# Turning the routed tiles on TensorE instead of VectorE in a gated cross-attention and mixture-of-experts kernel

### What is the reference?

```python
E, TOPK, H, I, NSH = (8, 2, 256, 640, 2)
topk_w, topk_i = jax.lax.top_k(jax.nn.sigmoid(xt @ w_router.T), TOPK)
...
gate = jax.nn.silu(jnp.einsum('th,eih->tei', xt, wg))
up = jnp.einsum('th,eih->tei', xt, wu)
expert_out = jnp.einsum('tei,ehi->teh', gate * up, wd)
out = jnp.einsum('te,teh->th', comb, expert_out)
...
x = x + jnp.tanh(g_ffn[0]) * (out + shared)
```

### What was edited?

A tile is loaded by one DMA in its natural layout, rows of 264 elements. TensorE turns it with two transposes into the PSUM bank `ps_t`, between gate chunk 0 of one tile and the down projection of the one before, one tile ahead; ScalarE copies the bank to `tile_t` between the tanh of chunk 0 and the ring fill. The VectorE transpose goes, as does the host's permutation of the gate and up weights.

```diff
@@ sync: load_tile
-                for a in range(QUADRANTS):
-                    sp.dma_start(tile_in[a * QUADRANT:(a + 1) * QUADRANT, slot, 0:D].rearrange("i (c e) -> i c e", c=QUADRANTS),
-                                 src[:, a * D // QUADRANTS:(a + 1) * D // QUADRANTS].rearrange("(c i) e -> i c e", c=QUADRANTS)
-                                 ).then_inc(r_ld[slot], 16)
-                sp.dma_start(tile_in[:, slot, D:ROW], src[:, D:ROW]).then_inc(r_ld[slot], 16)
+                sp.dma_start(tile_in[:, slot, :], slots[bass.ds(row, P), :]).then_inc(r_ld[slot], 16)
@@ tensor
+            def turn_in(q, r):
+                j = SLOTS_IN * q + r
+                pe.wait_ge(r_ld[r % SLOTS_IN], 16 * (q + r // SLOTS_IN + 1))
+                if not isinstance(j, int) or j >= 1:
+                    pe.wait_ge(r_xtc, j)
+                for k in range(KC):
+                    mm = pe.transpose(ps_t[:, k * P:(k + 1) * P], tile_in[:, r % SLOTS_IN, k * P:(k + 1) * P], ident)
+                mm.then_inc(r_xt, 1)
...
-                    pe.wait_ge(r_turned, j + 1)
+                    pe.wait_ge(r_xtc, j + 1)
...
                     gate_chunk(q, r, 0)
+                if inner or s + 1 < SLOT_TILES:
+                    turn_in(q, r + 1)
                 if inner or s >= 1:
                     down_tile(q, r - 1)
...
             pe.wait_ge(table_ready, 1)
+            turn_in(0, 0)
             shared_down(3, 1, 1)
@@ scalar
+            def copy_in(q, r):
+                act.wait_ge(r_xt, SLOTS_IN * q + r + 1)
+                act.activation(tile_t[:, r % 2, :, :].rearrange("p a b -> p (a b)"), ps_t[:, 0:D], ACT.Copy).then_inc(r_xtc, 1)
...
                     tanh_chunk(s, 0)
+                if inner or s + 1 < SLOT_TILES:
+                    copy_in(q, r + 1)
                 if inner or s + WEIGHTS_AHEAD < SLOT_TILES:
                     fill_ring(q, r + WEIGHTS_AHEAD)
...
             fill_ring(0, 0)
+            copy_in(0, 0)
             fill_ring(0, 1)
@@ vector
-                if n < B - 1:
-                    save_base(n, ps_y[:, :, n % PAIR, :])
-            def turn_tile(q, r):
-                j = SLOTS_IN * q + r
-                dve.wait_ge(r_ld[r % SLOTS_IN], LOADS_IN * (q + r // SLOTS_IN + 1))
-                if not isinstance(j, int) or j >= 2:
-                    dve.wait_ge(r_gu, 3 * (j - 1))
-                dve.transpose(out=tile_t[:, r % 2, :, :].rearrange("p k (c i) -> p c k i", c=QUADRANTS),
-                              in_=tile_in[:, r % SLOTS_IN, 0:D].rearrange("p (c k j) -> p c k j", c=QUADRANTS, k=KC)
-                              ).then_inc(r_turned, 1)
+                save_base(n, ps_y[:, :, n % PAIR, :])
...
-                if inner or s + 1 < SLOT_TILES:
-                    turn_tile(q, r + 1)
...
-            turn_tile(0, 0)
-            save_base(B - 1, ps_y[:, :, (B - 1) % PAIR, :])
@@ host
-        "w_routed": np.concatenate(all_rows(by_quadrant(L0_ffn_wg), by_quadrant(L0_ffn_wu), L0_ffn_wd), -1),
+        "w_routed": np.concatenate(all_rows(L0_ffn_wg, L0_ffn_wu, L0_ffn_wd), -1),
```

More of the change, by code:

```diff
@@ L55 @@
 SLOTS_IN = 6
-QUADRANT = 32
-QUADRANTS = P // QUADRANT
-LOADS_IN = 16 * (QUADRANTS + 1)
 RING = 3
@@ L274, in build @@
         r_ld = [sem(f"r_ld{i}") for i in range(SLOTS_IN)]
-        r_turned, r_add = sem("r_turned"), sem("r_add")
+        r_xt, r_xtc, r_add = sem("r_xt"), sem("r_xtc"), sem("r_add")
         router_exp = sb("router_exp", [P, BT, E])
@@ L364, in load_tile @@
                 row = sp.value_load(row_i[0:1, bass.ds(j, 1)], min_val=0, max_val=REGION * REGIONS - P)
-                src = slots[bass.ds(row, P), :]
-                for a in range(QUADRANTS):
-                    sp.dma_start(tile_in[a * QUADRANT:(a + 1) * QUADRANT, slot, 0:D].rearrange("i (c e) -> i c e", c=QUADRANTS),
-                                 src[:, a * D // QUADRANTS:(a + 1) * D // QUADRANTS].rearrange("(c i) e -> i c e", c=QUADRANTS)
-                                 ).then_inc(r_ld[slot], 16)
-                sp.dma_start(tile_in[:, slot, D:ROW], src[:, D:ROW]).then_inc(r_ld[slot], 16)
+                sp.dma_start(tile_in[:, slot, :], slots[bass.ds(row, P), :]).then_inc(r_ld[slot], 16)
             sp.wait_ge(x_norm_ready, HV * B)
@@ L1375, in gate_up_rows @@
         return np.concatenate(cols, -1)
-    def by_quadrant(w):
-        w = np.asarray(w)
-        n = w.shape[0]
-        return w.reshape(n, I, QUADRANTS, KC, QUADRANT).transpose(0, 1, 3, 2, 4).reshape(n, I, D)
     def down_rows(down):
```

### What did one profiled run look like?

One profiled execution on the slowest core, in us unless ns is written; L12 is line 12 of the kernel. 1 busy time (PEld: TensorE's weight loads), 2 busy tenths in 40 slices (PEclk: granted clock), 3 DMA queues, 4 the chain that ended last, 5 costly groups with the idle time before them and its releaser, 6 DMA issues.

```text
span 417.5 us, 8098 instructions
## 1 busy us (share of the span) xinstructions
PE 369.5 (89%) x2668; PEld 321.7 (77%) x2669; DVE 252.3 (60%) x831; ACT 217.8 (52%) x512; POOL 92.0 (22%) x102
## 2 busy tenths in 40 slices
PE   5987675785998999999993899999999999999990
PEld 4655454564877888788882789999999999999980
DVE  1898979999977988765740432444544444444430
ACT  4699899987677666402100244545455454554310
POOL 6641600001000100017175000122121212212121
PEclk9999898989999999999998699999999999999996
DMA  6149488615032000003899913232323323232121
GB/s 180 35 184 414 168 285 319 259 68 203 2 112 93 0 2 27 0 3 116 312 418 430 401 34 66 32 46 40 39 40 40 47 36 42 42 40 27 25 25 13
DMA packets 30387, 48.69 MB, mean 117 GB/s; under 512 B 19424, under 2 KB 26640, under 8 KB 27408
## 3 DMA queue, kind: packets, MB, share of 16 engines
q1 hardware_dynamic: 24448, 40.80, 27.9%
q0 software_dynamic: 4464, 6.26, 8.5%
q10 hardware_dynamic: 1440, 1.18, 0.9%
HBM read 39.46 MB, written 8.77 MB: 116 GB/s over the span
## 4 chain that ended last, share of the span: by engine, by line
PE 76%; ACT 8%; DVE 8%; another core or an unknown queue 4%; issue 1%; DMA 1%; POOL 0%; ACTq 0%; POOLq 0%; DVEq 0%
PE ps_c L787 20%; PE ps_o L805 12%; PE ps_c L651 12%; PE ps_n L787 5%; PE ps_pt L658 5%; PE ps_pt L568 5%; PE ps_n L651 4%; ACT weights L889 4%; PE ps_o L583 3%; DVE weights L1076 3%; PE ps_f L557 2%; PE ps_n L658 2%; DVE weights L1092 2%; ACT weights L895 2%
## 5 line engine op out<-in xcount | busy, mean ns | idle before, releaser
L787 PE MATMUL ps_c<-tile_t,weights 128*128 128x128 f32 x736 | 89.5, 275 | 0.0
L787 PEld LDWEIGHTS ps_c<-tile_t,weights 128*128 128x128 f32 x736 | 87.6, 192 | 1.2
L1142 DVE SCALAR_TENSOR_TENSOR gate_silu<-gate_tanh,ps_c 128x256 f32<-128x256 f32 x76 | 31.9, 420 | 80.8 <-ACT gate_tanh L989 41.9
L481 POOL DMA_INDIRECT out<-y_sb,tile_in x23 | 35.7, 1554 | 148.2 <-DVE y_sb L1330 148.2
L889 ACT ACTIVATE weights<-weights 128x256 f32<-128x256 f32 x128 | 63.1, 498 | 0.1
L651 PE MATMUL ps_c<-x_norm_t,weights 128*128 128x256 f32 x240 | 57.5, 387 | 1.3 <-DVE hidden L1145 1.3
L1076 DVE SCALAR_TENSOR_TENSOR weights<-weights 128x256 f32<-128x256 f32 x128 | 54.6, 489 | 5.4 <-ACT weights L876 5.1
L994 ACT ACTIVATE weights<-weights 128x2560 f32 x23 | 53.7, 2337 | 7.4 <-issue 7.4
L568 PE MATMUL ps_pt<-ident,weights 128*128 128x128 f32 x256 | 39.7, 306 | 20.0 <-ACT weights L895 20.0
L805 PE MATMUL ps_o<-weights,hidden 128*128 x230 | 53.6, 380 | 0.6 <-DVE hidden L1145 0.6
L568 PEld LDWEIGHTS ps_pt<-ident,weights 128*128 128x128 f32 x256 | 33.4, 159 | 26.5 <-issue 25.7
(11 more groups left out here) (185 smaller groups left out, 466.4 us busy)
## 6 DMA issues: line engine op xcount, KB each, us to landing
weights<-w_routed SPq DMA_DIRECT2D x8, 1920.0 KB, 22.8
weights<-t_rows SPq DMA_DIRECT2D x14, 1024.0 KB, 5.6
weights<-w_shared SPq DMA_DIRECT2D x1, 3840.0 KB, 17.2
tile_in<-slots SPq DMA_DIRECT2D x92, 32.0 KB
slots<-pad_row SPq DMA_DIRECT2D x1, 1188.0 KB, 11.2
out<-y_sb ACTq DMA_DIRECT2D x4, 256.0 KB
weights<-x SPq DMA_DIRECT2D x2, 256.0 KB, 3.7
x_in<-x SPq DMA_DIRECT2D x2, 256.0 KB, 3.7
```

The source lines that it names most:

```text
L481: pool.indirect_dma_start(out=out, out_offset=bass.IndirectOffsetOnAxis(ap=tile_in[:, slot, ID_COL:ID_COL + 1].bitcast(U32), axis=0), in_= ...
L787: mm = pe.matmul(ps_chunk[c][:, part * cw + i * P:part * cw + (i + 1) * P], ring[r % RING][:, a:a + P], tile_t[:, r % 2, k, :], start=(k = ...
```

### How long did it take before?

| | before |
|---|---|
| median of 3 runs | 419.86 us |
| lowest, highest | 419.25, 422.36 us |
| the profiled execution: its time, its span | 419.25, 417.5 us |
| TensorE matmuls, busy | 369.5 us, 89% |
| VectorE, busy | 252.3 us, 60% |
| ScalarE, busy | 217.8 us, 52% |
| GpSimd, busy | 92.0 us, 22% |
| share of TensorE in the chain that ended last | 76% |

### Did it help?

The edit cost 1.2% of the run time.

| | before | after |
|---|---|---|
| median | 420.71 us (4 runs) | 426.64 us (4 runs) |
| lowest, highest | 419.25, 422.36 | 425.44, 427.81 |
| ratio, 95% interval | | 1.0124 [1.0077, 1.017] |
| profiled execution: time, span | 419.25, 417.5 | 428.81, 427.0 |
| VectorE, ScalarE busy | 252.3, 217.8 us | 244.1, 224.6 us |

The change makes the kernel 1.2% slower. The medians of four runs carry some scatter: over all 21 executions of the changed kernel the median is 426.07 us (423.25 to 430.0), and over the 29 of the kernel before that ran beside the experiments it is 421.2 us (416.3 to 424.12), so 4.9 us apart. The profiled execution of the changed kernel is one of the longer ones.

A forecast was written before the change was run, and what follows sets the result against it. TensorE was taken to bound the kernel from 254.5 us to the last down matmul. 419.86 + 4.9 us for the transposes gave 424.8, said as 425.0 us, 8 times in 10 between 423.0 and 428.0.

The forecast's parts named there:

- the delay that the copy gives to ScalarE's weight fill: On ScalarE in each routed tile, the copy out of PSUM pushes the ring fill back by about 0.38 us.
- the base of the sum: The time of the kernel before, 419.86 us, to which the cost of the transposes was added.
- TensorE is the limit from the first gate matmul to the last down projection: From 254.5 us TensorE is busy 40.00 of 40.00 us, 6.63 us per tile; added matmul time goes to the end.
- Two transposes cost 0.215 us: On TensorE behind gate chunk 0: four transposes take 0.43 us, two 0.215; 23 tiles add 4.9 us.
- The copy on ScalarE stays hidden: ScalarE idles 0.88 us after the fill, and the copied tile is wanted only some 4.5 us later.
- The first tile is loaded before TensorE gets to its transposes: Ahead of the routed tiles: the first tile's load ends while the shared down still runs, before TensorE needs it.
- The VectorE work and the small-packet loads that go bring nothing: Per tile, 0.44 us off VectorE and four of five loads off the queue; neither limits the loop, counted as nothing.
- Gaps of 0.1 us at each tile: On TensorE in the routed loop: gaps of this size at each tile would give 427 us.
- The strongest way to the other side: Transposes hide under weight loads, or the last tile reaches the output sooner: about 419.5 us; within 1% given 0.22.
- the 0.2 us added for gaps: On TensorE: changed operands or waits before the transposes may leave gaps, so 425.0 us was said instead of 424.8.

### Why was the prediction right?

It forecast 425.0 us, between 423.0 and 428.0, and slower by over 1% as the likeliest. The changed kernel took 426.64 us against 420.71, ratio 1.0124 [1.0077, 1.017]. The mechanism held; one size inside it, the delay that the copy gives to ScalarE's weight fill, was set too high without effect on the sum, and the base of the sum was a little low.

**The main cause** is the time of 46 more f32 transposes of 128x128 on the engine that limits the routed stage. With the transposes alone put into the kernel before, it took 425.71 us, 1.0114 [1.0074, 1.0154] of before; with them alone taken out of the changed kernel, which left stale data in the tiles but every wait, signal and copy in place, it was back at 421.29 us, 1.0002 [0.9965, 1.0039] of before. The kernel before took 421.2 us beside both.

Point by point:

- *TensorE is the limit from the first gate matmul to the last down projection (the routed stage), so anything added there is added to the end.* Right. The stage grew from 151.11 to 155.77 us, and the part behind it stayed (11.85 and 11.73 us).
- *Two transposes cost 0.215 us, from the starts of four others and of what came behind them, so 23 tiles cost 4.9 us.* Right: 4.66 us for 22 pairs, or 0.212 each, and 0.22 for the first. With four transposes per tile in place of two the stage grew by 9.47 us over the kernel before, twice that. The step that mattered was to take starts and not durations: one transpose is listed with 0.273 us, and 46 of these would be 12.6 us. The Trainium skill, on the page "TensorE: Matmul & The Clock Gate", Part 4 (PE-mode transpose), has about 275 ns for a bf16 transpose of 128x128 in a kernel's context, most of it latency. By the duration this trace agrees, for f32 (0.273 us), but in a full queue a transpose here costs 0.106 to 0.108 us.
- *The copy on ScalarE stays hidden.* Right, with one size too high. It was said to push the fill of the weight ring back by about 0.38 us; the fill starts 0.93 us behind the start of tanh instead of 0.73, so 0.20 later. The copy starts 0.28 us behind the start of a tanh of 0.38 us, so the two overlap by 0.10, and the gap ahead of the fill fell from 0.34 to 0.27. ScalarE's idle time before the next tanh stayed at 0.9 us, and with the transposes out and the copy in, the stage took 151.11 us as before.
- *The first tile is loaded before TensorE gets to its transposes.* Right. Its load was issued at 247.59 us, such a load landed in 2.1 us in the median, and TensorE reached the pair at 257.12 without a gap.
- *The VectorE work and the small-packet loads that go bring nothing.* Right. In the routed loop VectorE does 2.7 us less in 40 us; the kernel before with one load per tile instead of five, which leaves the tiles not turned whole, has the same stage, 151.11 us, and took 1.0025 [0.999, 1.006] of before. With the VectorE work gone as well, in the changed kernel without its transposes, the stage is 151.11 us again.
- *Gaps of 0.1 us at each tile might bring 427.* There are none: 6.85 us per tile is the old 6.63 and the 0.22 of the pair.
- *The strongest way to the other side, transposes hidden under weight loads, or a shorter way out for the last tile.* Neither happened.

The median of four runs is 1.6 us above the forecast. Of that, 0.85 us is the base: the sum started from 419.86 us, the median of three runs, and the kernel before then measured 420.71 in four and 421.2 in 29. The rest is within the scatter of four runs: over all 21 executions the changed kernel has a median of 426.07 us, 4.9 above the 421.2, and 4.9 was the sum's term. Beside this 426.07 the forecast of 425.0 is 1.1 us low: its base was 1.3 us low, and the 0.2 us added for gaps, which didn't come, made up a little of that by luck.

The profiled executions mislead here: they differ by 9.5 us, and 4.7 us of that lie ahead of the routed stage, where the mean granted clock from 100 to 150 us was 1.00 before and 0.90 after. The code there is the same in the changed kernel without its transposes, whose granted clock in that window was 1.00, which entered its stage at 252.9 us and had the median of before. So that part is taken for scatter between executions and not for a price of the change. Its cause was not shown, and an effect of about 1 us there was not excluded.

### What carries over to other kernels?

Moving a transpose to TensorE costs its slots in the queue: where matmuls stand end to end, each f32 transpose of 128x128 adds its start-to-start time, here about 0.107 us, to the end, whatever it takes off an engine with slack. The Trainium skill, on "VectorE: DVE Perf Modes", section "Rules for kernel authors", advises TensorE for a 128x128 transpose where a PSUM destination will do; here the measurement decides the other way: VectorE (0.44 us for the two, in blocks of 32) with five loads in place of one was cheaper by 1.2% of the kernel's time, since VectorE and the loads had slack and TensorE had none. Compare a stage between two of its own events, not whole spans: the stage's length agreed to 0.01 us between kernels of equal TensorE work, while the executions of one kernel lay up to 7.8 us apart.

### What did the runs show of the hardware?

- An f32 transpose of 128x128 is hardly cheaper than an f32 matmul with 128 moving columns: about 0.107 us against 1.79 / 16 = 0.112 us from start to start. Only its weight load is shorter, 142 against 192 ns as listed. The Trainium skill, on "Perfetto Trace Analysis", section "Transposes", says that transposes have logic which skips the arithmetic; in time, these traces show almost nothing of it.
- 92 loads of 32 KB that place blocks and 23 of 4 KB, 13,250 packets more than one load of 132 KB per tile needs, cost the routed stage nothing that can be seen (151.11 us either way). The DMA engines' share from 300 to 340 us was 0.32 with the small loads and 0.24 with one load per tile.
- The time ahead of the routed stage isn't steady. In profiled executions the first gate matmul started at 254.5 us in the kernel before, at 256.3 with the transposes added and at 256.3 with one load per tile. In three kernels with the changed kernel's code ahead of the stage it started at 259.5 with two transposes, 252.9 with none and 255.3 with four. The mean granted clock from 100 to 150 us was 0.90, 1.00 and 0.97 in these three.
